# Key compression by halves and blocks, and routing in two halves of tiles

### Which function is being tuned?

```python
w_log = (hidden_states @ Wcmp + bcmp).reshape(Bq, C, RATIO)          # RATIO = 4, C = 512
w_cmp = jax.nn.softmax(w_log, axis=-1)
entries = jnp.einsum('bcr,bcrh->bch', w_cmp, hidden_states.reshape(Bq, C, RATIO, HID))
ck = apply_rope(rmsnorm(entries @ Wk + bk, kn_w), block_ends)
cv = entries @ Wv + bv
...
scores = jax.nn.sigmoid(xf @ gate_w.T)                               # 16 experts in 4 groups
scores = scores + expert_bias
sg = scores.reshape(T, G, E // G)
_, gidx = jax.lax.top_k(sg.max(axis=-1), TOPK_G)                     # the 2 best groups
gmask = jnp.zeros((T, G), bool).at[jnp.arange(T)[:, None], gidx].set(True)
masked = jnp.where(gmask[:, :, None], sg, -jnp.inf).reshape(T, E)
_, idx = jax.lax.top_k(masked, TOPK)                                 # 4 experts of each token
```

### What does the change do?

In `compress`: the logits and the softmax are done for tiles 0 to 7, then for tiles 8 to 15, each half with its own small tiles and its own PSUM bank; the subtractions that make `xT_lo` of chunks 0 and 1 stand between the softmax steps. The spread tile is zeroed once by GpSimd, and VectorE writes only the 32 columns of each tile that are not zero, one operation for two blocks. TensorE's order is new: entries block by block, the first two turned before the last two are made, the values after the sum of squares of the keys. The first half chunk of x is a DMA of its own behind Wcmp; smaller loads are reordered, `sel` is an eighth and less of its size, and Wk and Wv wait for the third chunk of x. In `front`: sigmoid and group ranking are done for tiles 0 to 7 before the logits of chunk 2 are copied, and for tiles 8 to 15 at the end; the ranking compares all groups with all groups in five operations where there were thirteen; the counting of picks stands after the second block of the shared expert, not the third.

```diff
-            for b in range(CB):
-                tiles = slice(b * TPC, (b + 1) * TPC)
-                dve.tensor_tensor(spread[:, tiles, :], b_soft[:, tiles].unsqueeze(2).to_broadcast([P, TPC, P]),
-                                  sel[:, :, :], ALU.mult).then_inc(wspread, 1)
...
+            def softmax(h):
+                lows = [lambda k=k: x_low_of(h, (k,)) for k in range(KC)]
...
+                dve.tensor_scalar(own, own, bcmp[:, 0:1], None, ALU.add).then_inc(wstep, 1)
+                lows[0]()
+                dve.wait_ge(wturn, 2 * h + 1)
+                dve.tensor_copy(by_tile[h][:, :], b_soft[h][0:HT, 0:P]).then_inc(wstep, 1)
...
+                lows[1]()
+                dve.wait_ge(wexp, h + 1)
...
+                lows[2]()
...
+                dve.tensor_tensor(blocks, shares.to_broadcast([P, 2, TPC, EPT]),
+                                  sel[:, :].unsqueeze(1).unsqueeze(1).to_broadcast([P, 2, TPC, EPT]),
+                                  ALU.mult).then_inc(wspread, 1)
+                lows[3]()
...
+            for h in range(2):
+                for n in range(h * HT, (h + 1) * HT):
+                    logit_of(n)
+                softmax(h)
...
+            logits_turned(0)
+            weights_turned(0)
+            turn(1)
             pe.wait_ge(bias_copy, 1)
             pe.wait_ge(nw_copy, 1)
...
+            entries(0)
+            logits_turned(1)
+            entries(1)
+            weights_turned(1)
+            tables()
+            entries_turned(0)
+            entries(2)
+            entries(3)
             turn(2)
...
+            entries_turned(1)
+            keys()
             turn(3)
...
             mm.then_inc(kssq, 1)
+            values()
...
+                def route(h, between=()):
+                    part = slice(h * NT // 2, (h + 1) * NT // 2)
+                    n = NT // 2
+                    dve.wait_ge(s_sig, h + 1)
...
+                    then(dve.tensor_tensor(beats, other, ours, ALU.is_gt))
+                    then(dve.tensor_tensor(ties4, other, ours, ALU.is_equal))
+                    for step in between:
+                        step()
...
+                    for tile in range(h * n, (h + 1) * n):
+                        count[0] += 1
+                        dve.max(best[:, tile, :], choice[:, tile, :]).then_inc(s_r, 1)
+                    dve.wait_ge(s_r, count[0])
...
+                for c in range(NCH):
+                    if c == 2:
+                        route(0)
+                    logits_copied(c)
                     if c + 1 < NCH:
                         piece_low(2 * c)
                         piece_low(2 * c + 1)
...
+                x_low(0, 0)
+                x_low(0, 1)
+                route(1, [lambda: x_low(0, 2), lambda: x_low(0, 3)])
...
-                        if c == 0 and q == 2:
+                        if c == 0 and q == 1:
                             counts()
```

More of the change, by code:

```diff
@@ L138, in compress @@
     product = sb("product", [P, 2, HID])
-    sel = sb("sel", [P, TPC, P])
+    sel = sb("sel", [P, EPT])
     bcmp = sb("bcmp", [P, 1])
@@ L148, in compress @@
     logit = sb("logit", [P, NT])
[L149 to L153, removed]
+    HT = NT // 2
+    HC = C // 2
+    by_tile = [sb(f"by_tile{h}", [HT, P]) for h in range(2)]
+    gmax = [sb(f"gmax{h}", [HT, EPT]) for h in range(2)]
+    gsum = [sb(f"gsum{h}", [HT, EPT]) for h in range(2)]
+    STRIDE = P + EPT
+    spread = sb("spread", [P, CB, TPC * STRIDE])
+    rows = sb("entries", [P, 2, HID])
     entT = sb("entT", [P, KC, C])
@@ L170, in compress @@
     xturn, x_high, x_low = sem("x_turned"), sem("xT_high"), sem("xT_low")
-    logits, wstep, wexp, wturn, wspread, ent, ent_act, ent_dve = (sem(n) for n in (
-        "logits", "softmax_step", "softmax_exp", "weights_turned", "weights_spread", "entries",
-        "entT_by_act", "entT_by_dve"))
+    logits, wstep, wexp, wturn, wspread, ent, ent_copied = (sem(n) for n in (
+        "logits", "softmax_step", "softmax_exp", "weights_turned", "weights_spread", "entries", "entT_copied"))
+    band_in, bcmp_in = sem("band_in"), sem("bcmp_in")
+    half_in = sem("x_first_half_in")
+    ent_rows, ent_turned, blank = sem("entries_in_rows"), sem("entries_turned"), sem("spread_blank")
     step, kproj, ksq, kssq, kms, krstd, vproj, consts = (
         sem(n) for n in ("step", "kproj", "ksq", "kssq", "kms", "krstd", "vproj", "consts"))
-    ent_rows, ent_turned = sem("entries_copied"), sem("entries_turned")
     nw_turn, nw_copy, tab_turn, tab_sin, ends_done = (sem(n) for n in (
         "norm_turned", "norm_copied", "tables_turned", "tables_scaled", "table_ends"))
-    b_soft = bank[3]
+    b_soft = [bank[2], bank[3]]
     b_kproj, b_vproj, b_kssq, b_krstd = bank[0], bank[1], bank[2], bank[3]
@@ L184, in _ @@
         def _(sp):
-            for c in range(NCH):
+            sp.dma_start(wcmp[:, :], t["Wcmp"].broadcast_to([P, HID])).then_inc(cmp_in, 16)
+            sp.dma_start(acc[:, 0:TPC // 2, :],
+                         t["x"][0:CH // 2, :].rearrange("(n p) d -> p n d", p=P)).then_inc(half_in, 16)
+            sp.dma_start(acc[:, TPC // 2:TPC, :],
+                         t["x"][CH // 2:CH, :].rearrange("(n p) d -> p n d", p=P)).then_inc(x_in[0], 16)
+            for c in range(1, NCH):
                 sp.dma_start(acc[:, c * TPC:(c + 1) * TPC, :],
                              t["x"][c * CH:(c + 1) * CH, :].rearrange("(n p) d -> p n d", p=P)).then_inc(x_in[c], 16)
+            sp.wait_ge(x_in[NCH - 2], 16)
+            sp.dma_start(wk[:, :, :], t["Wk"].rearrange("(k p) d -> p k d", p=P)).then_inc(k_in, 16)
+            sp.dma_start(wv[:, :, :], t["Wv"].rearrange("(k p) d -> p k d", p=P)).then_inc(k_in, 16)
             sp.dma_start(cos_sin[0:2 * ROT, :], t["cos"][0:2 * ROT, :]).then_inc(tab_in, 16)
             sp.dma_start(cos_sin[2 * ROT:4 * ROT, :], t["sin"][2 * ROT:4 * ROT, :]).then_inc(tab_in, 16)
-            sp.dma_start(wk[:, :, :], t["Wk"].rearrange("(k p) d -> p k d", p=P)).then_inc(k_in, 16)
-            sp.dma_start(wv[:, :, :], t["Wv"].rearrange("(k p) d -> p k d", p=P)).then_inc(k_in, 16)
+            sp.dma_start(wraw[:, :, :, :].rearrange("p a k d -> p (a k d)"), t["wh"][0, :, 0:3 * KC * D]).then_inc(w_in, 16)
             sp.dma_start(sin[:, :], t["sin"][0:2 * ROT, 0:S // 2]).then_inc(sin_in, 16)
-            sp.dma_start(wraw[:, :, :, :].rearrange("p a k d -> p (a k d)"), t["wh"][0, :, 0:3 * KC * D]).then_inc(w_in, 16)
+            sp.dma_start(band[:, 0:2 * P], t["band"]).then_inc(band_in, 16)
+            sp.dma_start(band[:, 2 * P:3 * P], t["band"][:, 0:P]).then_inc(band_in, 16)
             sp.dma_start(bo[:, :], t["bo"].broadcast_to([P, HID])).then_inc(bo_in, 16)
@@ L208, in _ @@
             act.dma_start(ident[:, :], t["ident"]).then_inc(cmp_in, 16)
-            act.dma_start(wcmp[:, :], t["Wcmp"].broadcast_to([P, HID])).then_inc(cmp_in, 16)
-            act.dma_start(bcmp[:, :], t["bcmp"].broadcast_to([P, 1])).then_inc(cmp_in, 16)
+            act.dma_start(bcmp[:, :], t["bcmp"].broadcast_to([P, 1])).then_inc(bcmp_in, 16)
             act.dma_start(norm_w[:, :], t["norm_w"]).then_inc(c_in, 16)
@@ L229, in _, with exps, entries_out, rows_out @@
             act.copy(cos_end[2 * ROT:P, :], norm_w[2 * ROT:P, 0:1].to_broadcast([P - 2 * ROT, C])).then_inc(nw_copy, 1)
-            act.wait_ge(wstep, 4)
-            act.activation(by_tile[:, :], by_tile[:, :], ACT.Exp).then_inc(wexp, 1)
-            for b in range(CB):
+            def exps(h):
+                act.wait_ge(wstep, 7 * h + 4)
+                act.activation(by_tile[h][:, :], by_tile[h][:, :], ACT.Exp).then_inc(wexp, 1)
+            def entries_out(h):
+                for j in range(2):
+                    act.wait_ge(ent_turned, 2 * h + j + 1)
+                    act.copy(entT[:, 2 * j:2 * j + 2, h * HC:(h + 1) * HC],
+                             bank[2 * h + j][:, :].rearrange("p (k c) -> p k c", k=2)).then_inc(ent_copied, 1)
+            def rows_out(b):
                 act.wait_ge(ent, b + 1)
-                act.copy(rows[:, b, :], bank[b][:, :]).then_inc(ent_rows, 1)
+                wait_for(act, ent_turned, b // 2 * 2)
+                act.copy(rows[:, b % 2, :], bank[b][:, :]).then_inc(ent_rows, 1)
+            exps(0)
             x_highs(1)
+            rows_out(0)
+            exps(1)
+            rows_out(1)
+            entries_out(0)
             act.wait_ge(w_in, 16)
@@ L238, in _ @@
                 act.copy(weight_piece(whi[0], k), wraw[:, :, k, :]).then_inc(w_high, 1)
-            for k in range(0, KC, 2):
-                act.wait_ge(ent_turned, k + 1)
-                act.copy(entT[:, k, :], bank[k][:, :]).then_inc(ent_act, 1)
+            rows_out(2)
+            rows_out(3)
             x_highs(2)
-            act.wait_ge(c_in, 16 * 7)
+            entries_out(1)
+            act.wait_ge(c_in, 16 * 5)
             act.wait_ge(kproj, 1)
@@ L265, in tables @@
                 for c in range(NCH):
```

(210 more changed lines are left out.)

13 lines of the change are left out of this document (1 added, 12 removed).

### What did one profiled run look like?

One profiled execution on the slowest core, in us unless ns is written; L12 is line 12 of the kernel. 1 busy time (PEld: TensorE's weight loads), 2 busy tenths in 40 slices (PEclk: granted clock), 3 DMA queues, 4 the chain that ended last, 5 costly groups with the idle time before them and its releaser, 6 DMA issues. The chain is left out here.

```text
span 2193.2 us, 43606 instructions
## 1 busy us (share of the span) xinstructions
PE 2119.0 (97%) x13137; PEld 1944.9 (89%) x13138; DVE 1451.3 (66%) x4594; ACT 1193.5 (54%) x3955; POOL 1360.8 (62%) x1956
## 2 busy tenths in 40 slices
PE   5799999999999999999999999898999999999997
PEld 3799999999999999999999999756899999999786
DVE  5688888888888888888888888756222222222675
ACT  2567667667667667667676666652233333333222
POOL 2697667667667677677667676516762025895671
PEclk9999999999999999999999999998999999999999
DMA  6600350000000000000000000046763234674561
GB/s 156 216 23 20 120 194 21 4 23 16 9 23 16 9 23 16 9 23 15 10 23 3 22 2 1 1 105 223 256 225 105 93 122 154 203 226 134 156 183 58
DMA packets 103163, 177.51 MB, mean 81 GB/s; under 512 B 18560, under 2 KB 57152, under 8 KB 102848
## 3 DMA queue, kind: packets, MB, share of 16 engines
q1 hardware_dynamic: 69360, 100.92, 15.0%
q10 hardware_dynamic: 23328, 40.73, 5.5%
q0 software_dynamic: 10288, 33.58, 4.7%
HBM read 108.06 MB, written 67.13 MB: 80 GB/s over the span
## 5 line engine op out<-in xcount | busy, mean ns | idle before, releaser
L1030 PE MATMUL bank<-whi,xT_lo 128*128 128x384 f32 x1024 | 366.9, 358 | 4.3 <-PEq L182 3.2
L1032 PE MATMUL bank<-whi,xT_hi 128*128 128x384 f32 x1024 | 345.5, 337 | 0.0
L1031 PE MATMUL bank<-wlo,xT_hi 128*128 128x384 f32 x1024 | 345.2, 337 | 0.0
L812 POOL TENSOR_TENSOR cross<-nat,rope_tables 128x128 f32<-128x128 f32 x256 | 111.5, 435 | 364.4 <-DVE nat L661 364.4
L738 ACT COPY probT<-bank 128x128 f32<-128x128 f32 (+3 forms) x256 | 109.2, 426 | 303.4 <-PE bank L573 303.2
L1924 DVE TENSOR_TENSOR shlo<-bank,shhi 128x256 fp32r<-128x256 f32 x76 | 32.3, 424 | 271.9 <-ACT shhi L1830 271.9
L674 DVE SCALAR_TENSOR_TENSOR prob<-taken,prob 128x32 f32<-128x32 f32 (+15 forms) x256 | 206.1, 805 | 0.9 <-ACT prob L749 0.8
L1030 PE MATMUL bank<-ring_hi,xslo 128*128 128x352 f32 x600 | 200.9, 335 | 1.4 <-DVE xslo L1918 1.4
L1030 PEld LDWEIGHTS bank<-whi,xT_lo 128*128 128x128 f32 x1024 | 193.5, 189 | 5.0 <-issue 3.5
L661 DVE TENSOR_TENSOR nat<-bank,bqk 128x256 f32<-128x256 f32 x256 | 108.8, 425 | 131.8 <-PE bank L1032 129.6
L1032 PE MATMUL bank<-ring_hi,xshi 128*128 128x352 f32 x600 | 194.5, 324 | 0.0
(11 more groups left out here) (291 smaller groups left out, 6351.1 us busy)
## 6 DMA issues: line engine op xcount, KB each, us to landing
slots_in<-zeros SPq DMA_DIRECT2D x41, 512.0 KB, 6.3
xslot<-slots_in ACTq DMA_DIRECT2D x76, 256.0 KB, 2.8
slots_out<-yslot ACTq DMA_DIRECT2D x76, 256.0 KB
staged<-in_wexp SPq DMA_DIRECT2D x32, 576.0 KB, 4.3
staged<-in_wexp SPq DMA_DIRECT2D x32, 512.0 KB, 3.8
wraw<-in_wh SPq DMA_DIRECT2D x16, 768.0 KB, 4.3
slots_out<-zeros SPq DMA_DIRECT2D x9, 512.0 KB, 6.4
acc<-in_x SPq DMA_DIRECT2D x4, 1024.0 KB, 12.2
```

What stands on the lines that cost most here:

```text
L812: pool.tensor_tensor(cross[:, :, :], nat[:, a.two, :, 0:2 * ROT], sin, ALU.mult).then_inc(s_mult, 1)
L1030: pe.matmul(out, wl_, xh_, start=first, stop=False)
L1031: pe.matmul(out, wh_, xl_, start=False, stop=False)
L1032: return pe.matmul(out, wh_, xh_, start=False, stop=last)
```

### How fast was the old version?

| | |
|---|---|
| time, median of 3 | 2195.69 us (2193.76 to 2196.24) |
| the profiled execution: its own time, its span | 2195.05 us, 2193.2 us |
| TensorE busy | 2119.0 us (97%) |
| VectorE, ScalarE, GpSimd busy | 1451.3, 1193.5, 1360.8 us |
| TensorE busy in the slices 1 and 2 of 40 | 5 and 7 tenths |
| granted TensorE clock, mean | 0.989 |

### What was expected?

TensorE, busy 97% of the span, was taken as the bound, waiting at the start and at the passage to the experts; 5.5 us from compression and 3.5 from routing make 9 us less: 2187 us, range 2180.5 to 2192.5.

### What happened to the run time?

Run time went down by 0.53%.

The kernel after takes 2183.44 us (median of 4, 2179.78 to 2185.92) against 2195.94 us: a ratio of 0.9947, 95% interval 0.9934 to 0.9959, or 11.6 us less by that ratio (9.0 to 14.5); the medians lie 12.5 us apart. The profiled execution is the slowest of the four, 2185.92 us, with a span of 2184.1 us; that of the kernel before was 2193.2 us.

A forecast was written before the change was run, and what follows sets the result against it.

The forecast's parts named there:

- 5.5 us from the compression: Start of the kernel: halved logits and softmax bring the heads' first matmul from 66.37 to near 61 us, 5.5 us less.
- 3.5 from the routing: Passage from gate to experts: ranking partly moved forward and shortened, counts placed earlier, together about 3.5 us less.
- the entries about 5 us earlier: Compression: first half's spread near 22 us, so TensorE's entries, which began at 27.45, start about 5 us earlier.
- the heads pass the lead on: Heads, after compression: bound by TensorE, they hand the 5.5 us won at their first matmul on to later stages.
- 2 us from the ranking in halves: Routing on VectorE: half the ranking goes into gate-loop waits, the rest has fewer operations; about 2 us less.
- most of 1.74 from the counts: Routing on VectorE: counts placed earlier save most of its 1.74 us of waiting for them.
- The price on TensorE, 4 us: Shared expert held up some 4 us by later logits copy and earlier counts, hidden in 6.4 us idle before the experts.
- the way to a slower kernel: Routing stalls gate loop and shared expert beyond the idle time, first softmax delays second half; near 2201 us, slower 0.05.
- 33 was forecast: Compression, second half: its spread still comes near 33 us, while TensorE is busy with the first two blocks and x.

### Why was the prediction right, and where a step missed?

The forecast was 2187 us, 2180.5 to 2192.5, by two terms, 5.5 us from the compression and 3.5 from the routing. The measured time is 2183.44 us: way and range held. In the profiled runs the compression brought 6.8 us and the stretch of the routing 2.9; that their sum lies so near the 9 us forecast is in part luck, as one term was too small and the other too large.

- **Main cause: the compression.** With it alone the kernel took 2185.23 us against 2194.41 us (ratio 0.9957, 0.9940 to 0.9974); with the routing alone 2193.35 us (0.9999, 0.9989 to 1.0008). Its core is what the forecast named: TensorE need not wait for the logits of all tiles. With all logits ahead of the first softmax again, TensorE waited 8.04 us for them in place of 3.22, and the first gate transpose, which opens the mixture of experts, came 4.5 us later: 4.5 of the 6.8 us.
- **Its size was the step that missed.** Forecast: the entries about 5 us earlier, and with them the heads 5.5 us earlier, at 61. Measured: the entries 3.1 us earlier, as TensorE turned the second chunk of x ahead of them; the keys 5.1 (before the change that turn stood between the entries and the keys); the heads 7.5, at 58.90 us in the profiled run of the change and 57.85 to 58.26 in three more kernels with the same compression. The gate came 6.8 us earlier there, and 8.3, 8.7 and 9.2 us in those three. The forecast left out that the projection of the values moved behind the keys' sum of squares: with it put back, the heads began 2.6 us later. Of that only 1.1 to 1.5 us came through the heads, and none to the gate in that one run, where the clock made up the rest.
- **That the heads pass the lead on** held: 6.35 us at their second item (one head's work on one tile), 6.9 at the last.
- **The routing's 3.5 us** reached the slots, but not the experts. With the routing alone the slots (the places to which the rows are scattered) came 4.0 us earlier against the first gate transpose, the scatter 1.5 and the experts 1.7; in the time that is not seen. In the profiled run of the change the same three were 5.8, 3.3 and 2.9 us, but there the gate's first 5 us ran at a granted clock of 0.68, where it was 0.50 before and with the same routing code alone: up to 1.8 us at the slots and 1.2 at the experts are not shown to be the routing's.
- **The wait that the forecast did not see** is the reason: GpSimd was still at the shared expert's third block when the slots were there. With that block on VectorE the scatter followed the end of the slots at 0.92 us, not 2.59, and the experts began 1.5 us earlier against the gate, 2.7 against the first ranking.
- **The split within the routing was wrong.** The forecast had 2 us from the ranking in halves and most of 1.74 from the counts. With the counts put back behind the third block of the shared expert, the slots came no earlier than before the change, and VectorE waited 4.93 us for the counts: the halves make the picks early, and only the counts behind the second block let TensorE use them. The earlier counts with the old ranking were not tried; as VectorE waited 1.74 us for the counts in the kernel before, about that much is an estimate of the most that they could bring alone.
- **The price on TensorE, 4 us, and the way to a slower kernel did not come.** The shared expert's first matmul stands 30.6 us after the first gate transpose (1450.13 less 1419.53), 31.05 before (1457.42 less 1426.37), its last block ahead of the experts 78.1 us after it, 80.0 before. TensorE waited 0.70 and 0.47 us for copies of logits and 0.65 us at the counts. The first softmax, filled with subtractions, did not hold back the second half either: its spread came at 32.92 us, where 33 was forecast, with TensorE busy.

Open: what load order, spread and TensorE's order give beside the early first half and the place of the values. At the heads' first matmul these two are 4.6 and 2.6 of the 7.5 us, so that 0.3 is left; at the gate kernels with the same compression differ by 2.4 us, no less than what is left to explain.

### What carries over to other kernels?

Where a stage opens with a chain over all data, run the chain for the first half while the rest arrives, and look for work (here the values) that stands in the chain and is needed only at its end. When a chain on one engine gets shorter, move the steps that serve it on the others as well, and look at what the engine that takes its result is doing then: here the counts decided whether the gain existed, and GpSimd kept part of it. Read a lead some items into a stage, not at its first matmul, and look at the granted clock before calling a microsecond won or lost: here the clock alone took 1.5 us of the lead within the second item, and a quicker start of the gate, 0.6 of it a wait and the rest the clock, brought the slots of the whole change 1.8 us forward.

### What did the runs show of the hardware?

TensorE's clock moved the lead by one to two microseconds between kernels with the same compression. The first eight entry matmuls took 4.76 us in the profiled run of the change, with a granted clock of 0.75 (some at 1.2 GHz and some at 2.4 GHz), and 3.60 us with the shared expert's third block on VectorE, with 1.00 (all at 2.4 GHz). The two kernels have the same code up to there, and both began these matmuls at 24.37 us, behind a turn of x and waits of 2.51 us and over 3 us. The Trainium skill, "TensorE: Matmul & The Clock Gate", Part 1, "What's actually happening", says that how many matmuls run slow after a cold start differs from run to run; these two traces agree. The clock also fell behind a wait of 2.08 us (near 1405, to 0.83 over 10 us in the run of the change, and not in the run with the values put back) and behind one of 2.56 us (after the heads' first item, to 0.50 from 64.5 to 67.5 us).

Some of VectorE's operations of 0.42 us took three times as long beside GpSimd. Timeline of the kernel after, VectorE and GpSimd:

```profile
1464.69 1.55 POOL L1218 TENSOR_TENSOR ring_lo<-raw,ring_lo 128x512 fp32r<-128x512 f32 x1 [0.80 <-ACT ring_lo L1426]
...
1465.13 1.40 DVE L1552 TENSOR_TENSOR runs<-runs 128x256 f32<-128x256 f32 x1
```

The VectorE operation ends 0.29 us after GpSimd's; the same operation took 0.42 us in the kernel before (at 1476.08), with GpSimd idle. The Trainium skill, "SBUF — State Buffer", "SBUF: two separate sides", says that the port pair which the two engines share is an exclusive lock held for a whole instruction; this row agrees.
